# Masked attention on one core: three f32 blocks a sweep, a byte mask and a ring of five key tiles

**Profiler page.** How to read it: one execution, slowest core, us unless ns; L and a number is a source line. 1 busy time by engine, 2 the same in 40 slices (tenths; PEclk the granted TensorE clock), 3 DMA queues, 4 the chain that set the end, 5 groups by cost and what they waited for, 6 DMA issues and landing times.

```text
span 1908.4 us, 35624 instructions
## 1 busy us (share of the span) xinstructions
PE 1852.2 (97%) x13856; PEld 772.6 (40%) x13856; DVE 1544.2 (81%) x1585; ACT 1482.4 (78%) x1772; POOL 1584.4 (83%) x701
## 2 busy tenths in 40 slices
PE   6989999999999999999999999999999999999987
PEld 3334434444344443444444434344444444344332
DVE  6778877888878887788877888778877888777875
ACT  4968896788967888678886888768887688967763
POOL 0988989788997989978998888978889789898864
PEclk9999999999999999999999999999999999999999
DMA  7423342423524335233442325433353334433211
GB/s 242 141 72 92 115 133 90 132 77 111 158 71 129 89 113 152 74 109 97 134 121 91 107 80 147 119 100 106 93 135 112 108 92 122 126 97 92 59 39 46
DMA packets 167772, 206.16 MB, mean 108 GB/s; under 512 B 18864, under 2 KB 117296, under 8 KB 167600
## 3 DMA queue, kind: packets, MB, share of 16 engines
q1 hardware_dynamic: 166736, 203.50, 36.3%
q10 hardware_dynamic: 864, 0.34, 0.1%
HBM read 153.43 MB, written 50.33 MB: 107 GB/s over the span
## 4 chain that ended last, share of the span: by engine, by line
PE 78%; DVE 9%; ACT 5%; issue 4%; POOL 3%; DMA 0%; DVEq 0%; SPq 0%; POOLq 0%; ACTq 0%
PE ps L772 21%; PE ps L759 20%; PE ps L727 14%; PE ps L741 8%; PE ps L809 7%; DVE ring L1057 7%; PE ps L734 6%; POOL acc L1274 3%; ACT ring L894 3%; PE ps L782 1%; PE ps L723 1%; DVE hT_lo L1066 0%; ACT squares L918 0%; DMA ring<-x 0%; PE ps L737 0%
## 5 line engine op out<-in xcount | busy, mean ns | idle before, releaser
L1057 DVE TENSOR_TENSOR ring<-ps,mask 128x1024 f32<-128x1024 f32 x1024 | 1220.7, 1218 | 295.3 <-PE ps L759 248.3
L894 ACT ACTIVATE ring<-ring 128x1024 f32<-128x1024 f32 x1024 | 1066.8, 1052 | 301.6 <-DVE ring L1057 288.1
L1274 POOL TENSOR_TENSOR acc<-acc,ring 128x1024 f32<-128x1024 f32 x380 | 910.5, 2424 | 25.9 <-ACT ring L894 25.7
L1274 POOL TENSOR_TENSOR acc<-ring 128x1024 f32<-128x1024 f32 x252 | 599.4, 2400 | 256.8 <-ACT ring L894 256.6
L759 PE MATMUL ps<-q_stack,k_stack 128*128 128x512 f16 x2048 | 604.0, 382 | 26.9 <-DVE ring L1057 23.0
L772 PE MATMUL ps<-ring,v_sb 128*32 128x512 f32 x4096 | 507.6, 602 | 0.1
L759 PEld LDWEIGHTS ps<-q_stack,k_stack 128*128 128x128 f16 x2048 | 162.7, 98 | 380.6 <-DVE ring L1057 141.0
L772 PEld LDWEIGHTS ps<-ring,v_sb 128*32 128x32 f32 x4096 | 107.5, 109 | 264.2 <-issue 214.7
L809 PE MATMUL ps<-acc,ones 128*32 128x512 f32 x1008 | 131.2, 592 | 0.0
L734 PE MATMUL ps<-wv_hi,hT_lo 128*128 128x128 f16 x1024 | 100.1, 219 | 0.0
L734 PE MATMUL ps<-wv_hi,hT_hi 128*128 128x128 f16 x1024 | 100.1, 219 | 0.0
(11 more groups left out here) (88 smaller groups left out, 1518.3 us busy)
## 6 DMA issues: line engine op xcount, KB each, us to landing
x_in<-x SPq DMA_DIRECT2D x172, 256.0 KB, 3.0
edges<-adjT SPq DMA_DIRECT2D x128, 256.0 KB, 3.2
q_stack<-q_parts SPq DMA_DIRECT2D x256, 128.0 KB, 3.0
k_stack<-k_parts SPq DMA_DIRECT2D x256, 128.0 KB, 3.1
q_parts<-q_part SPq DMA_DIRECT2D x128, 128.0 KB, 1.9
k_parts<-k_part SPq DMA_DIRECT2D x128, 128.0 KB, 2.3
out<-x_in SPq DMA_DIRECT2D x60, 256.0 KB, 2.0
ring<-x SPq DMA_DIRECT2D x4, 512.0 KB, 5.5
```

Source lines behind the costliest of these rows:

```text
L894: nc.scalar.activation(tile, tile, ACT.Exp, scale=SCALE / UP / UP).then_inc(s["prob_ready"], 1)
L1057: nc.vector.tensor_tensor(ring[:, slot_of(kt, pair), :].rearrange("p (a n) -> p a n", n=HALF), ps_s(j), mask[:, kt:kt + 1, half * HALF:(ha ...
L1274: nc.gpsimd.tensor_tensor(acc[:, group, pair, :], first_of, ring[:, slot_of(kt, pair), :], ALU.add).then_inc(s["sum_done"], 1)
```

**Old kernel.**

| what | value |
|---|---|
| time, median of 3 runs | 1907.11 us (1906.05 to 1907.27) |
| profiled execution: its own time, its span | 1910.52 us, 1908.4 us |
| granted TensorE clock, mean | 0.995 |
| busy: TensorE, VectorE, ScalarE, GpSimd | 97%, 81%, 78%, 83% |
| chain that ended last: TensorE, VectorE, ScalarE, GpSimd | 78%, 9%, 5%, 3% |
| mask operation on VectorE (L1057), 128x1024 from PSUM, x1024 | 1218 ns |
| tensor_tensor on VectorE from PSUM, 128x512 (L1110) | 680 ns |
| scalar_tensor_tensor on VectorE from PSUM, 128x512 (L1083) | 683 ns |

**Reference program.**

```python
h = relu(layernorm(x))                                # x: 8 x 1024 x 512, f32
q, k, v = heads(h @ Wq + bq), heads(h @ Wk + bk), heads(h @ Wv + bv)   # 16 heads of 32
scores = einsum('bhqd,bhkd->bhqk', q, k) * 32 ** -0.5
scores = where(adj[:, None] == 0, -inf, scores)       # adj: 8 x 1024 x 1024, int32
out = einsum('bhqk,bhkd->bhqd', softmax(scores), v)
return x + out.reshape(b, s, 512) @ Wo + bo
```

**Modification.** The blocks of a sweep go from four to three with the same f32 matmuls. The ring has five key tiles instead of four, and its slots run on through the sweeps. The mask is one byte an edge (1 where there is none) instead of a bf16 number; VectorE multiplies it by -1e30 and adds the scores in one operation. The pieces of the other products, and the operations that follow them, are at new steps. At the start, part of the first value products is made ahead of the second low halves, and the low half of the output weights is made in four parts.

```diff
-RING_KT = 4
+RING_KT = 5
-BLOCKS = {6: ("p0", "p1"), 10: ("p2", "p3"), 14: ("p4", "p5", "dA"), 18: ("p6", "dB", "p7", "d7")}
+BLOCKS = {8: ("p0", "p1", "p2"), 14: ("p3", "p4", "p5", "dA"), 19: ("p6", "dB", "p7", "d7")}
 PRODUCTS = [
-    {("q", 0): (0, 2), ("q", 1): (2, 5), ("k", 0): (5, 8), ("y", 0): (8, 9), ("k", 1): (10, 13), ...
+    {("q", 0): (0, 2), ("k", 0): (2, 6), ("q", 1): (6, 8), ("y", 0): (8, 10), ("k", 1): (11, 13), ...
...
-RECIPROCAL_AT, SCALE_O_AT = 3, 5
-O_HIGH_AT, O_LOW_AT = [4, 15, 10, 5], [7, 19, 13, 9]
+RECIPROCAL_AT, SCALE_O_AT = 4, 6
+O_HIGH_AT, O_LOW_AT = [6, 16, 11, 6], [8, 18, 13, 7]
+OUT_WEIGHTS_AT = (5, 8, 11, 14)
-LAST_RECIPROCAL_AT, LAST_SCALE_O_AT = 2, 5
+LAST_RECIPROCAL_AT, LAST_SCALE_O_AT = 4, 6
-UNIT_BLOCKS = {6: ("p0", "p1"), 10: ("p2", "p3"), 14: ("p4", "p5", "dA", "d4", "d5"), 18: ("p6", "d6", "p7", "d7")}
+UNIT_BLOCKS = {8: ("p0", "p1", "p2"), 14: ("p3", "p4", "p5", "dA", "d4", "d5"), 19: ("p6", "d6", "p7", "d7")}
 LAST_BLOCKS = {6: ("p0", "p1"), 10: ("p2", "p3"), 14: ("p4", "p5", "dA", "d4", "d5"), 16: ("p6", "d6"), 17: ("p7", "d7")}
-EARLY_LOWS = [("t", 0), ("t", 1), ("t", 2), ("t", 3), ("q", 0), ("k", 0), ("t", 4), ("t", 5), ("t", 6), ("t", 7), ("q", 1), ("k", 1)]
+EARLY_LOWS = [("t", 0), ("t", 1), ("t", 2), ("t", 3), ("q", 0), ("t", 4), ("t", 5), ("k", 0), ("t", 6), ("t", 7), ("q", 1), ("k", 1)]
-        mask = sb("mask", [P, QT, S], BF16)
+        mask = sb("mask", [P, QT, S], U8)
-        def slot_of(kt, pair):
-            return kt % RING_KT * PAIRS + pair
+        def slot_of(V, kt, pair):
+            return (V * QT + kt) % RING_KT * PAIRS + pair
...
-                            early("v", 0)
...
-                    pe.wait_ge(s["high_ready"], QT // 2 * (t + 1) + (2 if t else 0))
-                    products(kind, t, 0, 0, DC, bank, None)
+                    early_rounded(kind, t)
+                    if (kind, t) == ("q", 1):
+                        early_v_rounded()
...
+            def early_rounded(kind, t):
+                pe.wait_ge(s["w_hi_ready"], "qk".index(kind) + 1)
+                pe.wait_ge(s["high_ready"], QT // 2 * (t + 1))
+                products(kind, t, 0, 0, DC, early_bank(PRO_CHUNKS.index((kind, t))), None)
+            def early_v(parts_of_v):
+                bank = early_bank(PRO_CHUNKS.index(("v", 0)))
+                for tt in range(QT // 2):
+                    for n, (hl, wl) in enumerate(parts_of_v):
+                        for c in range(DC):
+                            i = nc.tensor.matmul(bank[:, tt * P:(tt + 1) * P], (hT_hi, hT_lo)[hl][:, c, tt * P:(tt + 1) * P], (w_hi, w_lo)[wl][WV][:, c, 0:P],
+                                                 start=(tt, hl, wl, c) == (0, 0, 0, 0), stop=(tt, wl, c) == (QT // 2 - 1, 1, DC - 1))
+                return i
+            def early_v_rounded():
+                pe.wait_ge(s["low_ready"], LOWS_BEFORE[BANK_LEFT_BY["v", 0]])
+                pe.wait_ge(s["w_hi_ready"], 3)
+                early_v(((0, 0), (1, 0)))
+            def early_v_low():
+                pe.wait_ge(s["w_lo_ready"], 3)
+                early_v(((0, 1),)).then_inc(s["chunk_ready"], 1)
...
                 nc.scalar.activation(mask[:, kt, half * HALF:(half + 1) * HALF], edges[:, i % EDGE_SLOTS, :].bitcast(U32), ACT.Relu,
-                                     bias=big[:], scale=-BIG).then_inc(s["mask_ready"], 1)
+                                     bias=one[:], scale=-1.0).then_inc(s["mask_ready"], 1)
...
-                before = (V - 1, kt + QT - RING_KT) if kt < RING_KT else (V, kt - RING_KT)
-                if not (kt < RING_KT and very_first):
-                    W, k = before
+                W, k = divmod(V * QT + kt - RING_KT, QT)
+                if W >= 0:
...
-                nc.vector.tensor_tensor(ring[:, slot_of(kt, pair), :].rearrange("p (a n) -> p a n", n=HALF), ps_s(j),
-                                        mask[:, kt:kt + 1, half * HALF:(half + 1) * HALF].to_broadcast([P, 2, HALF]), ALU.subtract)\
+                nc.vector.scalar_tensor_tensor(out=ring[:, slot_of(V, kt, pair), :].rearrange("p (a n) -> p a n", n=HALF),
+                                               in0=mask[:, kt:kt + 1, half * HALF:(half + 1) * HALF].to_broadcast([P, 2, HALF]), scalar=-BIG,
+                                               in1=ps_s(j), op0=ALU.mult, op1=ALU.add)\
...
-                        if first and up == 1 and j == 7:
-                            weights_low(3)
+                        if first and up == 1 and j in OUT_WEIGHTS_AT:
+                            out_weights_low(OUT_WEIGHTS_AT.index(j))
...
+            def out_weights_low(c):
+                dve.wait_ge(s["w_hi_ready"], 4)
+                i = nc.vector.scalar_tensor_tensor(out=w_lo[WO][:, c, :], in0=staging(WO)[:, c, :], scalar=UP, in1=w_hi[WO][:, c, :],
+                                                   op0=ALU.mult, op1=ALU.subtract)
+                if c == DC - 1:
+                    i.then_inc(s["w_lo_ready"], 1)
...
```

More of the change, by code:

```diff
@@ L263 @@
 U32 = mybir.dt.uint32
+U8 = mybir.dt.uint8
 HALF = 512
@@ L301 @@
 PRODUCTS = [
[4 rows of a table removed]
[4 rows of a table added]
 ]
 HIGH_AFTER = [
[4 rows of a table removed]
[4 rows of a table added]
 ]
 SQUARE_AFTER = [
[4 rows of a table removed]
[4 rows of a table added]
 ]
 LOW_AFTER = [
[4 rows of a table removed]
-]
[L327 to L331, removed]
-RECIPROCAL_AT, SCALE_O_AT = 3, 5
-O_HIGH_AT, O_LOW_AT = [4, 15, 10, 5], [7, 19, 13, 9]
[4 rows of a table added]
+]
+STATS_AT = {(1, 13): 0, (1, 14): 1, (1, 20): 2, (1, 22): 3, (1, 23): 4, (1, 24): 5, (1, 26): 6, (1, 28): 7}
+MEANS_AT, RSTD_AT, SHIFT_AT = (1, 30), (2, 0), (2, 2)
+NORMALISE_AT = {(2, 5): 0, (2, 6): 1, (2, 8): 2, (2, 11): 3, (2, 21): 4, (2, 30): 5, (3, 2): 6, (3, 7): 7}
+BIAS_AT = {(0, 2): 0, (0, 4): 1, (0, 7): 2, (0, 8): 3, (0, 17): 4, (0, 24): 5, (0, 25): 6, (1, 1): 7}
+MASK_AT = {3: [17, 19, 20, 24, 26, 27, 28, 30], 0: [4, 9, 11, 12, 15, 17, 19, 24]}
+RECIPROCAL_AT, SCALE_O_AT = 4, 6
+O_HIGH_AT, O_LOW_AT = [6, 16, 11, 6], [8, 18, 13, 7]
 MASK_FIRST = [2 * i - 3 for i in range(2, 2 * QT)]
 LIMIT_AT = 23
-LAST_RECIPROCAL_AT, LAST_SCALE_O_AT = 2, 5
+OUT_WEIGHTS_AT = (5, 8, 11, 14)
+LAST_RECIPROCAL_AT, LAST_SCALE_O_AT = 4, 6
+LAST_O_HIGH_AT, LAST_O_LOW_AT = 6, 8
 EDGE_SLOTS = 4
@@ L463, in fast_attention @@
         eps = sb("eps", [P, 1])
-        big = sb("big", [P, 1])
+        one = sb("one", [P, 1])
         gap = sb("gap", [P, 1])
@@ L772, in weighted @@
                     i = nc.tensor.matmul(ps[h * DH:(h + 1) * DH, BANK_O, :], v_sb[:, up % 2, kt, h * DH:(h + 1) * DH],
-                                         head_of(ring[:, slot_of(kt, h // 2), :], h), start=kt == 0, stop=kt == QT - 1, tile_position=(0, h * DH))
+                                         head_of(ring[:, slot_of(V, kt, h // 2), :], h), start=kt == 0, stop=kt == QT - 1, tile_position=(0, h * DH))
                 i.then_inc(s["pv_done"], 1)
@@ L807, in denominators @@
                 for h in range(HG):
-                    tile = acc[:, TERMS.index(term), h // 2, :] if term in "AB" else ring[:, slot_of(int(term), h // 2), :]
+                    tile = acc[:, TERMS.index(term), h // 2, :] if term in "AB" else ring[:, slot_of(V, int(term), h // 2), :]
                     i = nc.tensor.matmul(ps[h * DH:(h + 1) * DH, BANK_D, :], ones[:], head_of(tile, h),
@@ L856, in early @@
                 if kind in "qk":
-                    pe.wait_ge(s["w_hi_ready"], "qk".index(kind) + 1)
-                    pe.wait_ge(s["high_ready"], QT // 2 * (t + 1) + (2 if t else 0))
-                    products(kind, t, 0, 0, DC, bank, None)
+                    early_rounded(kind, t)
+                    if (kind, t) == ("q", 1):
+                        early_v_rounded()
                     pe.wait_ge(s["low_ready"], LOWS_BEFORE["t", QT // 2 * (t + 1) - 1])
@@ L872, in _ @@
                 early(kind, t)
+            early_v_low()
             pe.wait_ge(s["const_loaded"], 16 * 2)
@@ L892, in exp @@
                 act.wait_ge(s["score_masked"], U * TILES + j + 1)
-                tile = ring[:, slot_of(*divmod(r, PAIRS)), :]
+                tile = ring[:, slot_of(U * SWEEPS + half, *divmod(r, PAIRS)), :]
                 nc.scalar.activation(tile, tile, ACT.Exp, scale=SCALE / UP / UP).then_inc(s["prob_ready"], 1)
@@ L972, in graph @@
                             o_high_last(0)
-                        if j == O_HIGH_AT[up] and not (first and up == 0):
+                        if j == (LAST_O_HIGH_AT if last and up == UNITS - 1 else O_HIGH_AT[up]) and not (first and up == 0):
                             y_read = chunk_no(ALL, (b, 1, "y", QT - 1)) + 1 if up == 1 and not first else None
@@ L1169, in graph @@
                             scale_o(U, 0)
-                        if j == O_LOW_AT[up] and not (first and up == 0):
+                        if j == (LAST_O_LOW_AT if last and up == UNITS - 1 else O_LOW_AT[up]) and not (first and up == 0):
```

(10 more changed lines are left out.)

**Forecast.** The prediction took TensorE's own stream as the bound: 14.5 us saved on f16/f32 changes, 2 us more at the start, minus about 1 us for grown waits, so 1907 - 15 = 1892 us, range 1880 to 1902.

**Outcome.** The edit hardly moved the run time (-0.16%).

The new kernel takes 1905.47 us (median of 20 runs, 1900.65 to 1910.42), the kernel before 1908.97 us (median of 20, 1905.62 to 1915.22). The ratio is 0.9984, with a 95% interval of 0.9976 to 0.9992: 1.5 to 4.6 us faster. The forecast was 1892 us, in a range of 1880 to 1902. The profiled execution of the new kernel took 1905.11 us, with a span of 1903.0 us.

A forecast was written before the change was run, and what follows sets the result against it.

The forecast's parts named there:

- The price of a block: f16/f32 changes in TensorE's sweeps: 0.10 us in, 0.13 out, 0.23 a block; 63 of 64 sweeps lose one, 14.5 us.
- TensorE's own stream sets the time: Steady part: TensorE busy 480.32 of 483 us, VectorE and GpSimd with some 65 to 81 us to spare, so TensorE bounds.
- Minus about 1 us for steps whose waits grow: Loss of about 1 us taken off the gain, as chunks and blocks are packed otherwise and some steps' waits grow.
- the ring as the buffer between the engines: Ring of five keeps longer blocks from holding score writes; every block comes at least as long after its probabilities as before.
- 2 us at the start: At the start, value products fill TensorE's 2.06 us wait for the low half of the second tokens, gaining 2 us.
- The mask operation: VectorE's mask operation, now three-operand with a byte operand, takes no more than a few ns over its 1218.
- the rival: Byte operand slows VectorE's mask some 15%, 187 us; TensorE waits perhaps 0.5 us a sweep; about 1924 us; slower 0.06.

**Why the prediction was wrong.**

**The main cause.** One block fewer a sweep saved what was forecast, and waiting for VectorE gave it back. In each middle graph (the second to the seventh of eight, from its first score to the next graph's) TensorE spends 1.67 us less on changes between f16 and f32 and waits 1.64 us longer, all of it ahead of score products, whose banks VectorE has yet to empty (2.23 us before, 3.99 now); the graph takes 230.48 us against 230.51. VectorE's pace does this: with its mask operation cut to half the columns, the waits fell from 5.68 to 1.59 us a graph (from 4.04 to 1.06 in the kernel before), the graph to 226.39 us, and the new kernel kept 1.13 us of its saving.

**The price of a block: right.** The forecast read 0.10 us into an f32 block and 0.13 out of it, 14.5 us over 63 sweeps. Over all matmuls of the two traces it is 0.093 and 0.116 us, and 63 x 0.209 = 13.2 us went: one change each way in 63 of the 64 sweeps. The Trainium skill says that changing the tiling mode drains TensorE (TensorEngine Tiling (Array Packing), Key Properties); the traces agree that a change costs time, 0.21 us a block, though the data type changes there as well and no run took the two apart.

**"TensorE's own stream sets the time": the step that failed.** It was read from a busy time of 480.32 us in 483, and so what left TensorE's stream was taken as time gained. In a middle graph of that kernel TensorE already waited some 3 of 230.5 us, 2.23 of them ahead of score products, which the modelled ends of matmuls mostly cover; VectorE's 9% of the chain that ended last was on the page. The Trainium skill warns of this reading (Perfetto Trace Analysis, Identifying the Most-Contended Engine): matmul busy time is a poor measure of how near a kernel is to its limit, as matmuls are pipelined. The trace agrees: the new kernel's TensorE is busy 12.5 us less, and the profiled execution is 5.4 us shorter.

**"Minus about 1 us for steps whose waits grow": mis-sized.** All waits grew by 7.3 us over the span, although the old trace holds some 2.5 us of irregular ones; in the six middle graphs alone the regular growth is about 10 us (6 x 1.64). The forecast looked at the ring as the buffer between the engines, and the ring of five did its part: between 80 and 1840 us VectorE's waits for slots that GpSimd still summed fell from 25.6 to 14.8 us. What ran out were the two pairs of score banks: in the same stretch VectorE's waits for scores rose from 229.5 to 264.0 us. A block lets VectorE work on two score tiles at most. Around a block of 3.57 us (1302.38 to 1305.95) VectorE stood idle for 1.65 us, and the scores behind it soon started 1.13 us apart, at its pace. Three blocks hide fewer tiles than four and leave more of them to the time between the blocks, where TensorE's other work is at places shorter than a mask operation. This is read from the timelines; no run gave the scores more banks. VectorE's average share of 80% did not show this. How much merging can cost was seen with three blocks and all other products at their old steps: 2000.68 us, 18.3 us of waits a middle graph. So the new steps did not lose the gain; they brought the waits down to 5.7 us.

**"2 us at the start": wrong.** The forecast took the wait for the second low half as gained, since value products would fill it. TensorE's idle 2.06 us ahead of the second low half did go, but the first score then waited 2.23 us for the keys' transfer and started at 34.80 us instead of 34.07. A wait was removed ahead of another that ended later. The value products were then behind TensorE already, but by the second graph's first score nothing of it was left: it came at 262.10 us, before at 262.04.

**The mask operation: right.** 1215 ns against 1218; the rival, a byte operand that slows it and so makes TensorE wait behind the longer blocks for 0.5 us a sweep, did not come about. The waits that it feared came without it, 0.2 us a sweep (1.64 us over a graph's 8). Four blocks at the old steps with the byte mask and the ring of five took 230.48 us a middle graph, so these two neither cost nor gain anything there.

**What the 3.5 us are.** The medians are 1905.47 and 1908.97 us. In the two traces nearly all of the difference, but for the old one's irregular waits, lies in the last graph and the end, 2.94 us. Changes of type are 1.46 us less there. The rest goes with TensorE's clock. These are the stretches near the end, of the old kernel and of the new one (busy time of PE, PEld, DVE, ACT and POOL, then the granted clock):

```profile
1830.00:1880.00 50.00, 38.75 (x215) 11.42 (x215) 37.24 (x34) 27.43 (x29) 35.17 (x19) 0.90 0.00 1
```

```profile
1826.00:1875.00 49.00, 39.18 (x237) 11.41 (x233) 38.22 (x36) 28.66 (x31) 36.19 (x19) 0.97 0.00 1
```

The means of 0.90 and 0.97 stand for about 10 and 3 us at the lower of the clock's two levels (1.2 of 2.4 GHz), where f16 matmuls of 512 columns start 0.42 us apart instead of 0.216. Over the last graph this cost some 3.6 us in the old kernel and 1.1 in the new one. It fell during or just behind idle times of TensorE: 3.67 and 3.99 us in the old kernel, 2.46 in the new. All other waits and the time behind the last matmul are together 1.0 us longer: the idle time before the first of the last output products went from 3.67 to 1.00 us, but that before the second half's from 1.28 to 2.46.

The runs show the clock too. The new kernel's 20 runs were granted 0.997 on average, and 13 runs of the old one, in the comparison with the four-block kernel, 0.995. At 0.996 six runs of the new kernel took 1906.18 to 1909.71 us and three of the old one 1905.39 to 1909.45. So much of the 3.5 us may be clock; whether the last unit's new steps raise it was not tried by itself. With four blocks and all steps as they were, but the new start, mask and ring, the idle time of 3.67 us was back and the last graph and the end took 260.80 us, as in the old kernel (260.74; new 257.80). So this part of the traces' difference comes with the blocks or the steps. Yet that kernel ran in 1906.44 us, too near to tell from 1905.47, and which of the parts gives the 3.5 us stays open.

**What to carry to other kernels.**

Before counting on time taken out of the busiest engine, add up its waits from the starts of its instructions against their back-to-back distance; a busy share of 99% can hide a second engine that is nearly as tight. Longer uninterrupted work on one engine can starve its partner once the buffers between them are used up: compare the length of the longest stretch with what these buffers hold. At the start, look for the wait that ends last before crediting one that goes. And when two kernels differ by a few tenths of a per cent, compare the clock they were granted first.

**What the runs showed of the hardware.**

An operation of VectorE with two inputs in SBUF took over twelve times as long beside GpSimd's sums. In the kernel before, the shift (128x8) took 2013 ns on average, in the new one, one step earlier in its program, 159 ns. VectorE, then GpSimd, in the kernel before:

```profile
620.22 2.02 DVE L1102 SCALAR_TENSOR_TENSOR shift<-mv,rstd 128x8 f32<-128x8 f32 x1 [0.42 <-ACT rstd L942]
```

```profile
619.83 4.70 POOL L1274 TENSOR_TENSOR acc<-ring 128x1024 f32<-128x1024 f32 x2 [2.98 <-ACT ring L894]
```

And in the new kernel:

```profile
618.44 0.16 DVE L1133 SCALAR_TENSOR_TENSOR shift<-mv,rstd 128x8 f32<-128x8 f32 x1
```

```profile
613.02 2.39 POOL L1311 TENSOR_TENSOR acc<-acc,ring 128x1024 f32<-128x1024 f32 x1
619.75 2.39 POOL L1311 TENSOR_TENSOR acc<-ring 128x1024 f32<-128x1024 f32 x1 [4.35 <-ACT ring L925]
```

The slow one begins within the first of two sums of about 2.4 us and ends at 622.24, about when that sum does; the quick one lies where GpSimd is idle. So it is in all six kernels run here: 2009 to 2028 ns in the 28 places beside a sum, 159 to 168 ns in the 14 without. The Trainium skill says that VectorE's operations with two SBUF inputs contend with GpSimd for its SBUF interfaces (GPSIMD Engine Reference, Specifications), and the traces agree; no run tested it alone. The mask operation has one input in SBUF, and its mean differs by 3 ns between the two kernels.
